# Relative attention: another order of the work in a slot, and ScalarE copies all bias rows

### Which function is being tuned?

```python
# b = 8, s = 512, d = 128, 16 heads of 8, window w = 128; all float32
qkv = (x @ Wqkv.T + bqkv).reshape(b, s, h, 3 * hd)
q, k, v = jnp.split(qkv, 3, axis=-1)            # each to (b, h, s, hd)
content = jnp.einsum('bhik,bhjk->bhij', q, k) / scale
offsets = jnp.clip(idx[None, :] - idx[:, None], -w, w) + w
rp = jnp.einsum('bhik,rk->bhir', q, Wr) + br    # a bias row of 257 per query
pos = jnp.take_along_axis(rp, offsets, axis=-1) # skewed to (s, s)
attn = jax.nn.softmax(content + pos, axis=-1)
out = jnp.einsum('bhij,bhjk->bhik', attn, v)
```

### What was edited?

Each engine now takes the whole slot in the order T0, T1, small work and values, R0, R1, S0, S1 in place of R0, S0, T0, values, R1, S1, T1. ScalarE copies the bias rows of both pairs, where VectorE copied those of the second pair, and one semaphore counts both. The ring is entered in the new order.

```diff
-        for pair in range(2):
-            for kind, u in (("R", n + AHEAD), ("S", n + LEAD), ("T", n)):
+        for kind, u in (("T", n), ("R", n + AHEAD), ("S", n + LEAD)):
+            for pair in range(2):
                 if live(u):
                     ring[kind, u, pair] = len(ring)
...
-                    sp.wait_ge(rel_taken_a, n + 1)
-                    sp.wait_ge(rel_taken_v, n + 1)
+                    sp.wait_ge(rel_taken, 2 * n + 2)
...
                 for n in range(FIRST, LAST):          # TensorE
-                    if live(n + AHEAD):
-                        biases_of(n + AHEAD, 0)
-                    if live(n + LEAD):
-                        scores(n + LEAD, 0)
-                    if live(n):
-                        turned(n, 0)
-                    if n % 2 and task(n):
+                    for pair in range(2):
+                        if live(n):
+                            turned(n, pair)
+                    if n % 2 == 0 and task(n):
                         misc(n)
                     if live(n - BEHIND):
                         values(n - BEHIND)
-                    if live(n + AHEAD):
-                        biases_of(n + AHEAD, 1)
-                    if live(n + LEAD):
-                        scores(n + LEAD, 1)
-                    if live(n):
-                        turned(n, 1)
-                    if n % 2 == 0 and task(n):
+                    for pair in range(2):
+                        if live(n + AHEAD):
+                            biases_of(n + AHEAD, pair)
+                    for pair in range(2):
+                        if live(n + LEAD):
+                            scores(n + LEAD, pair)
+                    if n % 2 and task(n):
                         misc(n)
...
-                def take_biases(n):                   # ScalarE
+                def take_biases(n, pair):
                     c = biases(n % 4)
-                    a_.wait_ge(rel_ready, 2 * n + 1)
-                    if n >= 2:
+                    a_.wait_ge(rel_ready, 2 * n + pair + 1)
+                    if n >= 2 and pair == 0:
                         a_.wait_ge(rel_stored[(n - 2) % 4], 16 * ((n - 2) // 4 + 1))
-                    a_.copy(rp[:, n % 2, 0:2, 0:c], psR[ring["R", n, 0] % RING][:, :, 0:c]).then_inc(rel_taken_a, 1)
+                    a_.copy(rp[:, n % 2, 2 * pair:2 * pair + 2, 0:c], psR[ring["R", n, pair] % RING][:, :, 0:c]
+                            ).then_inc(rel_taken, 1)
...
                 for n in range(FIRST, LAST):          # ScalarE
-                    if live(n + AHEAD):
-                        take_biases(n + AHEAD)
                     if live(n):
                         probabilities(n, 0)
-                    if n % 2 and task(n):
-                        rows(n)
-                    if live(n - BEHIND) and (n - BEHIND) % 4 == 3:
-                        gather(n - BEHIND)
-                    if live(n):
                         probabilities(n, 1)
                     if n % 2 == 0 and task(n):
                         misc(n)
+                    if live(n - BEHIND) and (n - BEHIND) % 4 == 3:
+                        gather(n - BEHIND)
+                    if live(n + AHEAD):
+                        take_biases(n + AHEAD, 0)
+                        take_biases(n + AHEAD, 1)
+                    if n % 2 and task(n):
+                        rows(n)
...
                 for n in range(FIRST, LAST):          # VectorE
+                    if n % 2 == 0 and task(n):
+                        misc(n)
                     if live(n + LEAD):
                         highest(n + LEAD, 0)
-                    if live(n + AHEAD):
-                        take_biases(n + AHEAD)
-                    if live(n + LEAD):
                         highest(n + LEAD, 1)
-                    if n % 2 == 0 and task(n):
-                        misc(n)
```

More of the change, by code:

```diff
@@ L3102, in relative_attention @@
         rel_ready = st.sem("rel_ready")
-        rel_taken_a = st.sem("rel_taken_a")
-        rel_taken_v = st.sem("rel_taken_v")
+        rel_taken = st.sem("rel_taken")
         rel_stored = [st.sem(f"rel_stored{j}") for j in range(4)]
@@ L3334, in room @@
                             pe.wait_ge(exp_done, 2 * u + half + 1)
-                        elif half == 0:
-                            pe.wait_ge(rel_taken_a, u + 1)
                         else:
-                            pe.wait_ge(rel_taken_v, u + 1)
+                            pe.wait_ge(rel_taken, 2 * u + half + 1)
                     return psR[x % RING]
@@ L3598, in highest @@
                                                accum_out=mx[:, n // 2 % 2, n % 2, g:g + 1]).then_inc(max_done, 1)
[L3600 to L3605, removed]
                 def misc(n):
```

### What does the profiler show before the change?

How to read it: one execution, slowest core, us unless ns; L and a number is a source line. 1 busy time by engine, 2 the same in 40 slices (tenths; PEclk the granted TensorE clock), 3 DMA queues, 4 the chain that set the end, 5 groups by cost and what they waited for, 6 DMA issues and landing times. The chain is left out here.

```text
span 5141.8 us, 78397 instructions
## 1 busy us (share of the span) xinstructions
PE 3630.8 (71%) x26871; PEld 2271.8 (44%) x26910; DVE 2498.4 (49%) x6284; ACT 1689.8 (33%) x3293; POOL 1745.0 (34%) x2260
## 2 busy tenths in 40 slices
PE   7917999999887586389898486354535572888655
PEld 4904556666567364234343265252235350222234
DVE  4524335555543375544544365633343813777671
ACT  1703334444335121244444121232104110655411
POOL 4852112222158253433332144452026151211114
PEclk9956559988988697589999698667657655999855
DMA  4537558887644204122321302332033342111124
GB/s 146 81 78 213 162 166 244 254 241 223 193 123 51 69 11 132 43 67 53 75 54 39 84 9 90 97 88 65 0 105 63 93 96 81 56 62 60 61 81 96
DMA packets 476660, 515.10 MB, mean 100 GB/s; under 512 B 46166, under 2 KB 434076, under 8 KB 473948
## 3 DMA queue, kind: packets, MB, share of 16 engines
q1 hardware_dynamic: 397724, 432.65, 28.6%
q0 software_dynamic: 75104, 71.31, 7.7%
q10 hardware_dynamic: 3456, 6.29, 0.3%
HBM read 304.19 MB, written 236.21 MB: 105 GB/s over the span
## 5 line engine op out<-in xcount | busy, mean ns | idle before, releaser
L3489 ACT ACTIVATE a_pT<-a_psR 128x1024 f32<-128x1024 f32 x256 | 262.3, 1024 | 525.6 <-PE a_psR L3403 525.6
L3596 DVE CUSTOM_DVE_ANT_0 a_t<-a_psR,a_pos 128x512 f32<-128x512 f32 x512 | 332.3, 687 | 211.0 <-PE a_psR L3374 79.3
L1704 DVE TENSOR_REDUCE a_mx<-a_psR 128x2 f32<-128x1024 f32 x256 | 301.0, 1219 | 99.9 <-PE a_psR L1543 88.4
L3397 PE MATMUL a_psR<-a_ident,a_t 128*128 128x128 f32 x2048 | 339.2, 319 | 7.2 <-ACT a_pT L3489 6.0
L1635 ACT ACTIVATE a_pT<-a_psR 128x1024 f32<-128x1024 f32 x256 | 261.1, 1025 | 220.8 <-PE a_psR L1561 217.5
L3397 PEld LDWEIGHTS a_psR<-a_ident,a_t 128*128 128x128 f32 x2048 | 267.4, 162 | 102.0 <-issue 59.4
L3289 POOL CAST a_mz<-a_mx 128x8 bf16<-128x8 f32 x64 | 13.9, 218 | 755.1 <-DVE a_mx L3596 686.0
L4373 POOL DMA_INDIRECT X<-m_ys,m_xi x156 | 244.8, 1570 | 56.0 <-issue 44.6
L3605 DVE COPY a_rp<-a_psR 128x766 f32<-128x766 f32 (+1 forms) x128 | 113.7, 889 | 285.9 <-PE a_psR L3358 277.3
L1230 DVE TENSOR_REDUCE a_mx<-a_psR 128x1 f32<-128x512 f32 (+1 forms) x256 | 147.4, 618 | 169.2 <-PE a_psR L1012 168.6
L938 POOL TENSOR_SCALAR_AFFINE_SELECT a_pT<-a_pT 128x256 f32<-128x256 f32 (+1 forms) x192 | 104.4, 544 | 336.4 <-ACT a_pT L1117 330.6
(11 more groups left out here) (560 smaller groups left out, 9299.3 us busy)
## 6 DMA issues: line engine op xcount, KB each, us to landing
PR<-a_rp SPq DMA_DIRECT2D x96, 766.0 KB, 5.5
a_pos<-PR SPq DMA_DIRECT2D x64, 768.0 KB, 6.7
a_pos<-PR SPq DMA_DIRECT2D x64, 512.0 KB, 6.2
a_spreadi<-INV SPq DMA_DIRECT2D x32, 512.0 KB, 8.0
PR<-a_rp SPq DMA_DIRECT2D x32, 510.0 KB, 5.1
XS<-in_XS_fill_dram SPq DMA_DIRECT2D x6, 2574.0 KB, 13.4
m_xs<-XS SPq DMA_DIRECT2D x24, 528.0 KB, 5.5
r_wgu<-in_L_wgu_dram SPq DMA_DIRECT2D x64, 192.0 KB, 2.4
```

What stands on the lines that cost most here:

```text
L1704: v.tensor_reduce(mx[:, u // 4 % 2, u % 4, 2 * pair:2 * pair + 2], psR[x % RING][:], AX.X, ALU.max, negate=True).then_inc(max_done, 1)
L3397: pe.matmul(ps[:, e, j * 128:(j + 1) * 128], t[:, n % 4, 2 * pair + e, j * 128:(j + 1) * 128], ident[:], start=(j == 0), stop=False, is_tr ...
L3489: a_.activation(pT[:, n % PTB, 2 * pair:2 * pair + 2], psR[ring["T", n, pair] % RING][:], ACT.Exp).then_inc(exp_done, 1)
L3596: v.tensor_tensor_reduce(out=t[:, n % 4, g], in0=psR[ring["S", n, pair] % RING][:, e], in1=pos[:, it, g], scale=1.0, scalar=-3e38, op0=ALU ...
```

### How long did it take before?

| what | us |
|---|---|
| three timed runs | 5091.9, 5070.91, 5089.37 (median 5089.37) |
| span of the profiled execution, which is that execution's own time | 5141.8 |
| TensorE matmul busy over the span | 3630.8 (71%) |
| VectorE, ScalarE, GpSimd busy over the span | 2498.4, 1689.8, 1745.0 |
| bias copies of the stage, first and last start | 386.8 and 1354.8 |
| maxima of the stage (128x512, 512 of them), mean | 0.687 |
| exponentials of the stage (128x1024, 256 of them), mean | 1.024 |

### What happened to the run time?

Faster: a run takes 1.7% less time than it did.

The changed kernel takes 4997.94 us (median of 4 runs, 4990.23 to 5001.5) where the kernel before takes 5090.55 us (4 runs, 5070.91 to 5091.9): ratio 0.9834, 95% interval 0.9802 to 0.9867, so 1.7% faster. The profiled execution after has a span of 4998.9 us; that of before, 5141.8 us, lies 51 us above its own median, so the two traces differ by more than the medians.

What follows compares the result with a forecast made beforehand. The prediction took TensorE, paced by its granted clock, to bound the stage. About half of the 127 us of low clock would return, 5089 less 64, about 5025 us, range 4940 to 5100; the 25 us of new waits offset waits that go.

Steps and rivals of the forecast that it cites:

- the stage goes by the granted clock: TensorE bounds the stage, busy over 87% of the time in every stretch, and its pace follows the granted clock.
- half of the 127 us of low clock comes back: From 390 to 800 us the low clock costs about 127 us; about half returns, 5089 less 64.
- a stall throws the clock, and late bias rows make the stall: TensorE, 480 to 500 us: clock falls to 0.50 behind a stall from late bias rows; VectorE waited 5.47 us.
- the new order gives the loaded rows (pos) some 3 us of slack, so that the stalls shrink: Bias copies end about 1.5 us later, the maximum needing them 4.6 us later: some 3 us against the 5.47.
- shorter stalls are what brings the low clock back: More slack for the bias rows shrinks TensorE's stalls, and about half of the 127 us comes back.
- the work itself hardly changes: VectorE loses 128 copies, ScalarE gains them at about 0.79 us each; what moves is slack.
- the next slot's first turn waits 25 us in all for the second bias copy: Two 0.79 us copies end about 0.2 us behind the scores, 128 times, 25 us; waits of like size go.
- the copies' move to ScalarE does not count: 128 copies go from VectorE to ScalarE at about 0.79 us each; neither engine bounds the slot.

### Why was the prediction right, and where it missed?

The main cause of the gain is TensorE's clock: in the traces the relative attention runs 80 us at the low level, 1.2 GHz, where it ran 408 us. At 0.43 us lost for each us of low clock (148 matmuls in 20 us against 260) this is 141 of the 156 us by which the stage is shorter. The timed runs, which lie closer together than the two traces, agree. The kernel before has a mean granted clock of 0.791 at the median of 25 runs, the changed one 0.803 to 0.806 in its four: about 176 us less low clock, worth some 74 of the 97 us between these medians. At the same mean clock, 0.803, the fastest of the 25 runs took 5024.23 us and the changed kernel 5000.65, so some 24 us are not the clock.

The prediction named this lever and its direction. It expected 64 us back, 5025 us; the kernel took 4997.94 us, 93 us less than before and inside the range of 4940 to 5100. How the clock came back it had only in part, and two errors in its sum worked against each other, so that the closeness is partly luck.

- **That the stage goes by the granted clock: right.** From 390 to 800 us the clock rose from 0.61 and 0.67 to 0.91 and 0.96, and the matmuls done there from 3373 to 4770, with TensorE less busy than before. The Trainium skill, in "TensorE: Matmul & The Clock Gate", section "What's actually happening", says that the clock is low by default and is released by activity. The traces agree that there are two levels, 0.50 and 1.00; but the kernel before stayed at the low one for 124 us while the profile shows TensorE busy 20.00 of 20 us from 520 to 620 us, so a full busy column does not say that the clock will return.
- **That half of the 127 us of low clock comes back: mis-sized.** The prediction priced the low clock from 390 to 800 us at 127 us, by the pace of the next stretch, 2386 matmuls in 200 us. Nearly all of it came back there: at that pace the 4770 matmuls would take 400 of the 410 us. On the other side, the 127 us were read from an execution of 5141.8 us and taken off a median of 5089, which had some 50 us less to give back. All 127 off that median would have been 4962 us.
- **That a stall throws the clock, and late bias rows make the stall: right for the kernel before.** With the bias rows worked one slot earlier and nothing else changed, the maxima never waited for a load, the falls went from seven to one, and the median from 5095 to 5036 us (ratio 0.9961, 0.9921 to 1.0001). The store that the prediction took for the cause of the late maxima of 499.08 us, issued at 486.54, was the next unit's: it feeds the maxima of 505.81, and those of 499.08 waited for a load that was issued at 486.99 and took 12.1 us to land, where the median load takes 6.6.
- **That the new order gives the loaded rows (pos) some 3 us of slack, so that the stalls shrink: right in kind, about half in size.** At the seven places of the stage where the rows come late, they landed 2.9 to 4.6 us after the scores to which they are added were done, and now 1.1 to 3.1 us after, on average 1.5 us less. The stage presses the same transfers into less time (DMA share from 390 to 800 us 0.88 in place of 0.63 to 0.65), and a store of bias rows takes 6.1 us to land in place of 5.5. Still, TensorE's stalls of 1 us or more went from eight to two.
- **That shorter stalls are what brings the low clock back: this step failed for the new order.** With the new order and the second bias copy left on VectorE, the stalls stayed nearly as before (seven of 1 us or more, 12.2 us in all, against 13.4), and yet the kernel took 4997.18 us. What changed with the order is how long the clock stays down: 4 to 12 us in that kernel and 4 to 8 us in the changed one, 8 to 124 us before. The clock still fell six times where it fell seven times. The time came by the right lever through another step than the one foreseen.
- **That the work itself hardly changes: missed.** The bias rows of the two pairs now follow each other directly and run side by side on TensorE, 0.50 us for both in place of 0.51 us for each. The Trainium skill, same page, section "The mechanism" under the packing of small matmuls, says that matmuls on different rows of the array overlap; the four at a time in the timeline agree. Held apart by one wait, they cost 22 us of the gain (5020.47 us), a difference that the intervals of the two ratios do not quite separate.
- **That the next slot's first turn waits 25 us in all for the second bias copy: right in sum.** Its weight loads waited 24.2 us for it, in 61 waits and not in 128. Not seen was that the second scores wait for the first copy, 45.3 us in 98 slots. At full clock the new order is therefore hardly quicker than the old: without the price of the low clock the stage takes 809 us, before 824.
- **That the copies' move to ScalarE does not count: right.** The new order with VectorE still copying took 4997.18 us, and the old order with ScalarE copying 5084.11 us.

Which trait of the new order keeps the low stretches short is not settled. It is not the unbroken block of turns and values alone: with the values moved between the bias rows and the scores the kernel took 4999.62 us. Nor is that block enough: with it whole, but bias rows and scores of the pairs in turn, the kernel took 5116.34 us, with a wait of the turns for the maxima in nearly every slot and 29 falls. The bias pairs side by side are worth some 22 us at most. The four kernels at or below 5020.47 us are those that take both bias pairs and then both score pairs, each together, behind both turns; why this helps the clock was not shown.

One observation was left untested. In the old order most falls are short too; what costs are the few long ones. The six low stretches of 70 us and more in the traces of the kernel before, of the old order with ScalarE copying and of the old order with more slack all ended during a projection of the next sequence's queries, keys or values on TensorE, or within 6 us behind one, and only three of a sequence's sixteen slots have such a projection.

### What carries over to other kernels?

Where the granted clock of a matmul-bound stage averages 0.6, look at each fall by itself: what stalled TensorE just before it, and how long the clock stayed down. These are two levers. More slack for the transfer that comes late removed six of seven falls (58 us of median); another order of the same work left falls and cut their length (93 us). Judge lateness by the engine that bounds the stage: VectorE's wait for the loaded rows grew from 40.2 to 53.2 us while TensorE's own waits for the maxima shrank from 18.1 to 4.3. Small matmuls that use different rows of the array are worth trying next to each other (0.50 us for two pairs, 0.51 for one alone), and a new order has to be walked buffer by buffer, as two orders that looked alike (4997.94 and 5116.34 us) differed by the waits that the ring of three PSUM tiles put on TensorE.

### What did the runs show of the hardware that was not expected?

- A low clock can outlast its cause many times over: behind two stalls of some 1.5 us each it stayed at 1.2 GHz for 124 us of busy TensorE, in the old order; in the new order with VectorE still copying, behind a stall of 3.20 us, it was back after 8 us, and behind one of 1.82 us it did not fall at all.
- The clock can also fall with hardly a stall: in the changed kernel three of six falls came where TensorE had just before stood still for under 0.5 us at a time.
- The time of a program on one core can spread by 3% through this: 5024 to 5168 us in 25 runs of the kernel before, at mean granted clocks of 0.803 down to 0.776, against 4990 to 5002 us in 4 runs of the changed one.
- Work can be added at a small part of its price where it keeps TensorE from stalling: the values worked twice, 129 us of TensorE at full clock, cost 15 us of median, as no fall was left.
